# A prefetch hint for the closing branch of the six loops of a layered attention pipeline

## The chip, the cores and the metric

The kernel runs on one core of one Trainium2 chip. A core has five engines, each with a sequencer that reads its own stream of instructions: PE (TensorE, matrix products), DVE (VectorE), ACT (ScalarE), POOL (GpSimd) and SP (here: only DMA issues). The engines meet at semaphores. The metric is the device time of one execution in microseconds, as the median of several runs; smaller is better.

## The reference

The reference takes `x` and a context, each of 32 x 128 x 128 (32 sequences of 128 tokens of 128 numbers), and adds eight residual branches one after the other: four cross attentions and four feed-forward networks. The fourth branch is by far the largest. It is itself a stack of six layers, and each layer reads

```python
for i in range(DEPTH):          # DEPTH = 6
    x = attn_layer(shift_tokens(x), Wqkv[i], q_scale[i], k_scale[i], Wo[i]) + x
    x = ffn_layer(shift_tokens(x), ln_g[i], ln_b[i], W1[i], b1[i], W2[i], b2[i]) + x
```

`attn_layer` projects 128 numbers to queries, keys and values of 16 heads of 64, normalises and rotates queries and keys, attends within a band of 32 keys back, and projects back to 128. `ffn_layer` is a layer norm, a projection to 2 x 341, a gated GELU and a projection back.

## The kernel before

Everything stays in the core's on-chip memory; the eight branches are phases, one after the other. In each phase every engine has its own program, and the programs are tied together by semaphores alone. The change is in the phase `layer_stack` (L2067 on), which computes the six layers in one software pipeline.

The unit of work is one sequence of one layer: 6 x 32 = 192 of them. A *step* `m` brings sequence `m` into the pipeline and serves those that entered up to six steps ago: on PE it transposes the input of `m` (`turn_x`, L2614), projects it (`project`, L2646), makes scores for `m - 2` (`scores`, L2719 and L2725), transposes probabilities of `m - 4` and `m - 3` (`turn_probs`, L2756), multiplies them with the values of `m - 4` (`weighted_values`, L2776) and so on. Every fourth step is a *quad step*: it also does the feed-forward network of four sequences at once (`hidden`, L2827 and L2828; `ffn_output`, L2835). `turn_x` is the first matrix product of each step, so the starts of L2614 mark the steps of PE in the trace.

ACT evacuates matrix results from PSUM and does the exponentials (`evacuate_heads` L2318 is its first instruction in a step, `evacuate_probs` L2306 its last). DVE does the maxima (`maxima`, L2448, its first in a step), rotary products and sums (`sums_of_squares`, L2480, its last). POOL does the remaining element-wise work.

The order of the instructions on each engine is written out by hand in that engine's `step`. All four engines run the same driver, `layered_loop` (L2044 on). It goes through the layers in Python, so the code of each layer stands in the program by itself. Of a layer's 32 steps the first 8 (16 in layer 0) are written out one by one; the other 24 (16) are a loop on the chip, `eng.Fori` in L2060, with eight steps to a turn: three turns in layers 1 to 5 and two in layer 0. Each engine closes its own loop: it adds to its counter and compares and branches (shown as `ALU_OP` and `COMPARE_BRANCH` of L2060). There is no barrier between the engines there. So each engine meets 17 closing branches; 11 of them jump back and 6, one a layer, fall through into the next layer's written-out steps (after layer 5, into the steps that drain the pipeline). At the top of a turn stands one more register instruction of L2060, `FUSED_REGOPS` in the trace and `ISA` in the program's order, which makes the step number from the counter.

The other phases use `sequence_loop` (L73 on), whose loop stands in L87; it is not touched.

Of the kernel before, what the change touches and what calls it, by code (L numbers as in the profile page):

```python
# [2043 lines left out]
def layered_loop(eng, tiles, step):  # L2044


    total = LAYERS * tiles

    def edge(b):
        return 0 <= b < total  # L2050

    def inside(b):
        return True

    for layer in range(LAYERS):
        start = layer * tiles
        first = start + (8 if layer else 16)
        for m in range(start, first):
            step(m, m // QUAD, m % 8, edge, layer)
        with eng.Fori(0, (start + tiles - first) // 8) as i:  # L2060
            for k in range(8):
                step(8 * i + (first + k), 2 * i + (first + k) // QUAD, k, inside, layer)
    for m in range(total, total + 8):
        step(m, m // QUAD, m % 8, edge, LAYERS)


def layer_stack(nc, env, a):  # L2067
# [122 lines left out]
    with nc.Block() as block:  # L2190
# [31 lines left out]
        def _(pool):  # L2222
# [49 lines left out]
            def step(n, q, k, live, layer):  # L2272
# [15 lines left out]
                normalise(n - 4, u, 3, live)  # L2288
                normalise(n - 4, u, 2, live)
            layered_loop(pool, NB, step)  # L2290
            clear_stale(pool, env)

        @block.scalar
        def _(act):
# [92 lines left out]
            def step(m, q, k, live, layer):  # L2387
# [30 lines left out]
                evacuate_probs(m - 3, v, 1, 0, live)  # L2418
                evacuate_probs(m - 3, v, 1, 1, live)
            layered_loop(act, NB, step)  # L2420

        @block.vector
        def _(dve):
# [120 lines left out]
            def step(m, q, k, live, layer):  # L2544
# [44 lines left out]
                sines(m, u, 3, live)  # L2589
                sums_of_squares(m, u, 3, live)  # L2590
            layered_loop(dve, NB, step)

        @block.tensor
# [652 lines left out]
```

## Time and profile before

| | |
|---|---|
| median of 3 runs | 4495.72 us (4494.81 to 4501.11) |
| the profiled execution | 4496.44 us |
| its span, first to last instruction | 4494.6 us |
| busy: PE / DVE / ACT / POOL | 93% / 84% / 80% / 70% of the span |
| granted TensorE clock, mean over the span | 0.958 |

The profiled execution lasted 1.8 us longer than its span. PE is the busiest engine. The pipeline of six layers fills most of the span: the first closing branch of its loops starts at 903.4 us and the last at 3765.7 us.

### The profile page before, as it was taken

How to read it: one execution, taken by the hardware profiler on the slowest of the kernel's cores; microseconds unless marked ns; L12 is line 12 of the kernel's file. 1: busy time of each engine (PE TensorE's matmuls, PEld its weight loads, DVE VectorE, ACT ScalarE, POOL GpSimd, SP SyncE). 2: the span in 40 equal slices, each digit the busy share in tenths (PEclk: the TensorE clock that was granted, in tenths of full speed). 3: DMA queues.
4: the chain of work that ended last, by engine and by line, in shares of the span. 5: the costliest groups of instructions: out<-in, count | busy, mean ns of one | idle time of the engine just before them, and what ended most of it. 6: DMA issues, size and time to landing. Idle time of an engine off the chain costs nothing. (4 is left out here: it accounts for less than half of the span.)

```text
span 4494.6 us, 151390 instructions
## 1 busy us (share of the span) xinstructions
PE 4166.5 (93%) x51005; PEld 2759.3 (61%) x51005; DVE 3761.2 (84%) x9029; ACT 3599.0 (80%) x12939; POOL 3142.6 (70%) x4201
## 2 busy tenths in 40 slices
PE   6949999999999999999999999999999999677885
PEld 3426656666666666666666666666666666455543
DVE  4779989889889889889888889888889886688497
ACT  6938878888888888888888888888888887688335
POOL 2422288888879788889888788888888876444162
PEclk9969999999999999999999999999999999888886
DMA  2000000000000000000000000000000000000000
GB/s 63 0 21 1 0 8 2 2 3 16 13 3 2 3 21 8 3 3 9 14 8 3 3 12 12 8 3 3 16 12 3 3 3 2 1 0 0 29 1 19
DMA packets 38699, 37.87 MB, mean 8 GB/s; under 512 B 11382, under 2 KB 30068, under 8 KB 37748
## 3 DMA queue, kind: packets, MB, share of 16 engines
q1 hardware_dynamic: 38004, 28.97, 2.3%
q8 instruction: 391, 6.41, 0.6%
q14 instruction: 304, 2.49, 0.2%
HBM read 26.86 MB, written 2.10 MB: 6 GB/s over the span
## 5 line engine op out<-in xcount | busy, mean ns | idle before, releaser
L2326 ACT ACTIVATE stack_prob<-ps,stack_shift_by 128x128 f32<-128x128 f32 x3072 | 1078.7, 377 | 5.5 <-DVE stack_shift_by L2448 4.7
L2254 POOL TENSOR_TENSOR stack_qk<-stack_qk,stack_rsin 128x512 f32<-128x512 f32 x768 | 968.6, 1272 | 40.9 <-DVE stack_rsin L2473 40.9
L2261 POOL TENSOR_TENSOR stack_qk<-stack_qk,stack_inv 128x512 f32<-128x512 f32 x768 | 793.4, 1044 | 255.8 <-ACT stack_inv L2345 255.8
L2646 PE MATMUL ps<-local_wqkv,stack_xsT 128*128 128x512 f32 x1536 | 797.5, 601 | 7.1 <-DVE stack_vals L2496 3.0
L2268 POOL TENSOR_TENSOR stack_prob<-stack_prob,stack_rs 128x512 f32<-128x512 f32 x768 | 791.1, 1041 | 1.8 <-DVE stack_rs L2455 1.8
L2326 ACT ACTIVATION_READ_ACCUMULATOR stack_prob<-ps,stack_shift_by 128x1 f32 x3072 | 668.9, 218 | 0.0
L2448 DVE TENSOR_REDUCE stack_shift_by<-ps 128x4 f32<-128x512 f32 x768 | 524.3, 683 | 109.3 <-PE ps L2725 105.2
L2473 DVE TENSOR_TENSOR stack_rsin<-ps,stack_sin_t 128x256 f32<-128x256 f32 x1536 | 571.7, 413 | 0.0
L2462 DVE TENSOR_TENSOR stack_qk<-ps,stack_cos_t 128x512 f32<-128x512 f32 x768 | 525.2, 684 | 41.1 <-ACT stack_sq L2334 40.7
L2480 DVE TENSOR_REDUCE stack_ss<-stack_sq 128x8 f32<-128x512 f32 x768 | 514.0, 670 | 0.7 <-ACT stack_sq L2334 0.7
L2334 ACT ACTIVATE stack_sq<-ps 128x512 f32<-128x512 f32 x768 | 467.7, 609 | 50.8 <-PE ps L2646 43.9
L2306 ACT ACTIVATE stack_probT<-ps 128x512 f32<-128x512 f32 x768 | 427.4, 630 | 31.5 <-PE ps L2756 31.5
L2663 PE MATMUL ps<-local_wqkv,stack_xvT 128*128 128x512 f32 x768 | 433.4, 646 | 1.9 <-issue 1.6
L2776 PE MATMUL ps<-stack_probT,stack_vals 128*64 128x128 f32 x6144 | 425.6, 281 | 9.1 <-issue 7.0
L2776 PEld LDWEIGHTS ps<-stack_probT,stack_vals 128*64 128x64 f32 x6144 | 331.6, 138 | 165.7 <-issue 152.9
L2300 ACT ACTIVATE stack_qkT<-ps 128x512 f32<-128x512 f32 x384 | 230.9, 601 | 234.7 <-PE ps L2693 234.5
L2791 PE MATMUL ps<-local_wo,stack_oT 128*128 128x128 f32 x3072 | 389.0, 280 | 0.2 <-issue 0.2
L2791 PEld LDWEIGHTS ps<-local_wo,stack_oT 128*128 128x128 f32 x3072 | 361.2, 192 | 34.3 <-issue 24.5
L2646 PEld LDWEIGHTS ps<-local_wqkv,stack_xsT 128*128 128x128 f32 x1536 | 257.6, 191 | 179.0 <-issue 97.6
L2725 PE MATMUL ps<-stack_qkT 64*64 64x64 f32 (+1 forms) x12288 | 343.2, 232 | 0.0
L2725 PEld LDWEIGHTS ps<-stack_qkT 64*64 64x64 f32 x12288 | 311.1, 135 | 0.0
L2756 PEld LDWEIGHTS ps<-ident,stack_prob 64*128 64x128 f32 x6144 | 223.0, 139 | 94.8 <-issue 91.7
(342 smaller groups left out, 8601.7 us busy)
## 6 DMA issues: line engine op xcount, KB each, us to landing
local_wqkv<-L_ffn_Wqkv SPq DMA_DIRECT2D x30, 256.0 KB, 2.7
local_wo<-L_ffn_Wo SPq DMA_DIRECT2D x6, 512.0 KB, 4.5
out<-quantised_res SPq DMA_DIRECT2D x8, 256.0 KB, 2.3
local_w<-L_ffn_W SPq DMA_DIRECT2D x6, 341.0 KB
local_wqkv<-L_ffn_Wqkv SPq DMA_DIRECT2D x1, 1536.0 KB, 6.4
early_L_decay<-c_decay SPq DMA_DIRECT2D x1, 1024.0 KB, 10.7
local_w<-L_ffn_W SPq DMA_DIRECT2D x12, 64.0 KB
load_raw<-L_ffn_w SPq DMA_DIRECT2D x8, 64.0 KB, 2.0
```

What stands on the lines that cost most here:

```text
L2254: nc.gpsimd.tensor_tensor(qk[w][:, j, :, :], qk[w][:, j, :, :], rsin[j % 2][:, :, :], ALU.add).then_inc(rot_ready, 1)
L2261: nc.gpsimd.tensor_tensor(qk[w][:, j, :, :], qk[w][:, j, :, :], bcast(inv[:, w, 8 * j:8 * j + 8].unsqueeze(2), [P, 8, LH]), ALU.mult).then ...
L2268: nc.gpsimd.tensor_tensor(prob[w][:, g, :, :], prob[w][:, g, :, :], bcast(rs[:, w, HG * g:HG * g + HG].unsqueeze(2), [P, HG, P]), ALU.mult ...
L2326: last = nc.scalar.activation(prob[w][:, g, j, :], ps[:, 4 + g % 2, j * P:(j + 1) * P], ACT.Exp, bias=shift_by[:, w, h:h + 1], accum_out=s ...
L2448: nc.vector.tensor_reduce(shift_by[:, w, HG * g:HG * g + HG], bank, AX, ALU.max, negate=True).then_inc(shift_by_ready, 1)
L2462: nc.vector.tensor_tensor(qk[w][:, j, :, :], bank, bcast(cos_t[:, j // 2, :].unsqueeze(1), [P, 8, LH]), ALU.mult)
L2473: last = nc.vector.tensor_tensor(rsin[j % 2][:, :, o], bank[:, :, x], bcast(sin_t[:, j // 2, o].unsqueeze(1), [P, 8, 32]), ALU.mult)
L2480: nc.vector.tensor_reduce(ss[:, w, 8 * j:8 * j + 8, 0], sq[j % 2][:, :, :], AX, ALU.add).then_inc(ss_summed, 1)
L2646: nc.tensor.matmul(proj_bank(j), xsT[w][:, :], wqkv[:, 512 * j:512 * j + 512], start=True, stop=True).then_inc(proj_ready, 1)
L2725: last = nc.tensor.matmul(ps[part, 4 + p, j * P + keys.start:j * P + keys.stop], qkT[w][r, half, 0, j, part], qkT[w][r, half, 1, j, keys], ...
L2776: last = nc.tensor.matmul(PV[LH * p:LH * p + LH, j * P:(j + 1) * P], vals[w][:, LH * h:LH * h + LH], probT[w][:, 2 * half + p, j, :], star ...
L2791: last = nc.tensor.matmul(OUT[:, 0:P], oT[w][:, c, :], wo[:, c, :], start=c == 0, stop=c == 7)
```

## The change

Two arguments of the one line that opens the six loops:

```diff
--- before.py
+++ after.py
@@ -2057,7 +2057,7 @@
         first = start + (8 if layer else 16)
         for m in range(start, first):
             step(m, m // QUAD, m % 8, edge, layer)
-        with eng.Fori(0, (start + tiles - first) // 8) as i:
+        with eng.bass.Fori(0, (start + tiles - first) // 8, engines=[eng.engine], hint_back_edge=True) as i:
             for k in range(8):
                 step(8 * i + (first + k), 2 * i + (first + k) // QUAD, k, inside, layer)
```

`eng.Fori` was a short form of `eng.bass.Fori` for one engine. [...] Nothing else of the program's work is changed: no tile, no semaphore, no instruction moves past another.

On PE, around the entry of the loop of layer 1 (`stack_xsT` is the transposed input, `local_wqkv` the projection weights, `ident` the identity used to transpose; the branch row only enters the loop), before:

```order
L2835 MATMUL ps<-local_w2,XN 128x128 x12
L2646 MATMUL ps<-local_wqkv,stack_xsT1 128x512
L2060 UNCONDITIONAL_BRANCH
L2060 ISA
L47 REGISTER_ALU
L2614 MATMUL ps<-ident,stack_xin0 128x128
```

and now:

```order
L2835 MATMUL ps<-local_w2,XN 128x128 x12
L2646 MATMUL ps<-local_wqkv,stack_xsT1 128x512
L2060 UNCONDITIONAL_BRANCH
L2060 BRANCH_PREFETCH_HINT
L2060 ISA
L47 REGISTER_ALU
L2614 MATMUL ps<-ident,stack_xin0 128x128
```

One row has come in, as the first of the turn, ahead of the address arithmetic; the closing `COMPARE_AND_BRANCH`, some 360 such rows further down, jumps back to it.

On ACT, the same place as a difference (`stack_probT` holds transposed probabilities, `stack_oT` the heads' results):

```order
 L2306 ACTIVATE stack_probT0<-ps 128x8x64 x2
 L2060 UNCONDITIONAL_BRANCH
+L2060 BRANCH_PREFETCH_HINT
 L2060 ISA
 L2318 ACTIVATE stack_oT0<-ps 128x512
```

DVE and POOL get the same row at the same places: 6 new instructions on each of four engines, executed 17 times on each. SP's program is the same as before.

## Rows read from the trace of the kernel before

**Rows 1.** The page, part 1: busy time, share and count by engine.
```profile
PE 4166.5 (93%) x51005; PEld 2759.3 (61%) x51005; DVE 3761.2 (84%) x9029; ACT 3599.0 (80%) x12939; POOL 3142.6 (70%) x4201
```

**Rows 2.** Line L2060, whole span: engine's sequencer, ns min/median/max, first and last start.
```profile
L2060 PEldq COMPARE_BRANCH  x17: 79/3428/3830, 929.3 to 3762.1; - x17
L2060 DVEq COMPARE_BRANCH  x17: 55/63/63, 932.9 to 3765.7; - x17
L2060 ACTq COMPARE_BRANCH  x17: 40/45/45, 934.2 to 3765.6; - x17
```

**Rows 3.** The same line, 925 to 945 us: a branch taken in layer 0.
```profile
L2060 PEldq COMPARE_BRANCH  x1: 3472/3472/3472, 929.3 to 929.3; - x1
L2060 DVEq COMPARE_BRANCH  x1: 63/63/63, 932.9 to 932.9; - x1
L2060 ACTq COMPARE_BRANCH  x1: 45/45/45, 934.2 to 934.2; - x1
...
L2060 DVEq FUSED_REGOPS  x1: 99/99/99, 935.8 to 935.8; - x1
L2060 ACTq FUSED_REGOPS  x1: 68/68/68, 936.7 to 936.7; - x1
```

**Rows 4.** DMA queues, 929 to 935 us: packets, MB, share of 16 engines.
```profile
q8 instruction: 2, 0.03, 2.1%
```

**Rows 5.** PE timeline, same edge: start, us, line, work, idle before it.
```profile
931.00 1.02 PE L2646 MATMUL ps<-local_wqkv,stack_xsT 128*128 128x512 f32 x2
933.06 0.32 PE L2614 MATMUL ps<-ident,stack_xin 128*128 128x128 f32 x1 [1.04 <-issue]
```

**Rows 6.** ACT timeline: after the taken branch, and after one that fell through.
```profile
936.86 0.60 ACT L2318 ACTIVATE stack_oT<-ps 128x512 f32<-128x512 f32 x1 [1.62 <-issue]
...
1068.45 0.60 ACT L2318 ACTIVATE stack_oT<-ps 128x512 f32<-128x512 f32 x1
```

**Rows 7.** PE timeline, 1334 to 1352 us: after a taken branch of layer 1.
```profile
1334.07 0.68 PE L2756 MATMUL ps<-ident,stack_prob 64*128 64x64 f32 x15
1336.83 0.36 PE L2756 MATMUL ps<-ident,stack_prob 64*128 64x64 f32 x1 [2.08 <-issue]
```

**Rows 8.** PE timeline: starts of single steps, in pairs three steps apart.
```profile
977.34 0.27 PE L2614 MATMUL ps<-ident,stack_xin 128*128 128x128 f32 x1
1029.09 0.27 PE L2614 MATMUL ps<-ident,stack_xin 128*128 128x128 f32 x1
...
908.86 0.27 PE L2614 MATMUL ps<-ident,stack_xin 128*128 128x128 f32 x1
962.97 0.27 PE L2614 MATMUL ps<-ident,stack_xin 128*128 128x128 f32 x1
...
1851.80 0.27 PE L2614 MATMUL ps<-ident,stack_xin 128*128 128x128 f32 x1
1906.46 0.27 PE L2614 MATMUL ps<-ident,stack_xin 128*128 128x128 f32 x1
...
3465.60 0.27 PE L2614 MATMUL ps<-ident,stack_xin 128*128 128x128 f32 x1
3522.51 0.27 PE L2614 MATMUL ps<-ident,stack_xin 128*128 128x128 f32 x1
...
1309.51 0.27 PE L2614 MATMUL ps<-ident,stack_xin 128*128 128x128 f32 x1
1367.67 0.27 PE L2614 MATMUL ps<-ident,stack_xin 128*128 128x128 f32 x1
```

**Rows 9.** Windows of 16 us: busy us by engine, granted clock, DMA share, GB/s.
```profile
929.00:945.00 16.00, 14.57 (x187) 9.24 (x185) 10.13 (x25) 12.03 (x46) 9.79 (x12) 1.00 0.02 7
1063.00:1079.00 16.00, 15.47 (x208) 10.80 (x208) 12.83 (x34) 12.83 (x50) 11.27 (x14) 1.00 0.06 18
1329.00:1345.00 16.00, 12.77 (x119) 9.27 (x119) 6.33 (x14) 8.33 (x33) 6.36 (x8) 0.79 0.02 5
```

**Rows 10.** Waits, whole span: us in total, times, longest us.
```profile
POOL stack_qk L2261 <- ACT stack_inv L2345: 255.8, 192, 9.4
```

## The prediction

> **What bounds the kernel now.** I read the page first: PE is busy 93% of the span [rows 1], so PE bounds the pipeline wherever its sequencer keeps it fed, and a gain has to come from moments in which it does not. Since the change touches only closing branches, I then asked for the branch's own line. On PE the 17 compare-and-branch instructions take 79 ns at least and 3428 ns in the median [rows 2]. I went through the 17: the 11 that jump back take 3.35 to 3.83 us, the 6 that fall through about 80 ns. So a taken branch stops PE's sequencer for 3.4 us. On DVE and ACT the branch itself is recorded with about 60 and 45 ns [rows 2], but the first instruction behind it, the register operation at the top of the turn, starts 2.9 us (932.9 to 935.8) and 2.5 us (934.2 to 936.7) later [rows 3]. The wait is the same, only booked elsewhere. The DMA view says for what: between 929 and 935 us the instruction queue moved two packets of 16 KB [rows 4]. The code at the head of the loop is no longer in the engine and is fetched when the branch asks for it.
>
> How much of this reaches PE's array? The sequencer runs ahead: it met the branch at 929.3, while the last product of the turn ended at 932.02. That lead of 2.7 us hides most of the 3.4 us; PE then idles 1.04 us, released by "issue" [rows 5]. ACT meets the same wait later and idles 1.62 us; at a branch that falls through its next instruction has no idle time before it [rows 6]. In layers 1, 3 and 5 there is a second gap: 16 matrix products into the new turn PE idles 2.08 us, again on "issue" [rows 7]: the head of those loops lies close to the end of a fetched block, and the next block was not asked for before the first had arrived. There the granted clock of the 16 us window is 0.79 instead of 1.00, and PE completes 119 matrix products instead of 208 [rows 9].
>
> **What the edges cost in all.** I measure by the starts of PE's steps. Three steps of which the first is a quad step, without a jump, last 1029.09 - 977.34 = 51.75 us [rows 8]; the same stretch is 51.74 or 51.75 us in every layer. With a jump between the first and second step they last 54.11 us at least (962.97 - 908.86) and 54.66 at most (1906.46 - 1851.80) in layers 0, 2 and 4, five edges; and 56.91 (3522.51 - 3465.60) to 58.16 us (1367.67 - 1309.51) in layers 1, 3 and 5, six edges [rows 8]. So a short edge costs 2.4 to 2.9 us, a long one 5.2 to 6.4. The five short ones (2.4, 2.9, 2.6, 2.9, 2.5) make 13.3 us, the six long ones (6.4, 5.5, 6.2, 5.2, 5.2, 6.4) 34.9 us: 48.2 us in all. That is all there is to win, 1.07% of the time.
>
> **The change, part by part.**
>
> *The hint instruction.* 17 executions on each of four engines. The trace of before has no such instruction. Below: nothing, since the sequencers have a lead (2.7 us on PE [rows 5]). Above: each costs as much as the dearest register instruction in the rows, 99 ns on DVE [rows 3], uncovered: 17 x 0.1 = 1.7 us. It can't gain anything itself. I take 0.3 us, nearer to the covered end, because it stands where the lead is. If the cover were gone it would be the 1.7.
>
> *The short edges.* If the head block is asked for before the branch, the branch takes its 80 ns, PE's 1.04 us and ACT's 1.62 us vanish and DVE's top of the turn comes early enough to be hidden by the work queued there. The next thing that is late is nothing in particular: the step goes back to the 51.75 us form. Bounds: all 13.3 us saved, or, if the request starts only a little ahead of the branch, part of a wait left. PE's wait is 3.47 us against a lead of 2.7 [rows 3, 5], so a request that comes only 0.8 us earlier already ends PE's gap; ACT's needs 1.6 us.
>
> *The long edges.* Here the second block may still be asked for only after the jump. From the end of the branch to the next product took 1336.83 - 1333.4 = 3.4 us [rows 7] (the branch there started at 1330.0 and is one of those of 3.43 [rows 2]). With the hint the jump is made at 1330.1, so the second block is usable at 1333.5. Meanwhile PE has its lead of 2.7 us [rows 5], then the transposition of x (0.3 us) and 15 products of 0.68 us together [rows 7]: work until 1330.0 + 2.7 + 1.0 = 1333.7. The second gap is just covered. Its bounds: gone, or kept whole, in which case the six long edges still cost what they cost more than short ones, (34.9 / 6 - 13.3 / 5) = 3.1 us each, 19 us in all. I take it as covered, with 0.3 us left over at each of the 11 edges for things that don't come out so neatly: 3.3 us. The clock fell to 0.79 where PE idled 3.1 us within a few microseconds (1.04 and 2.08); at the short edge with 1.04 us it stayed at 1.00 [rows 9]. Without the gaps it should stay up.
>
> *POOL.* It waits up to 9.4 us for ACT in each step [rows 10]; whatever happens at its branches is covered.
>
> *The six exits.* A branch that is announced as taken and then falls through may find the wrong block loaded. Before, these cost nothing (80 ns, no idle on ACT [rows 2, 6]). Bounds: nothing, if the next block in sequence is loaded as well or is asked for as soon as the branch is decided; or one code wait per engine a little later. I take nothing, and make the other end a rival.
>
> **Sum.** Against the profiled execution: 4496.4 - 48.2 + 3.3 + 0.3 = 4451.8 us. That execution is 0.7 us over the median of the runs, so I forecast 4452 us, 1.0% faster. Its own range is 4446 (everything gone, with the scatter of the runs) to 4468 (the second gap of the long edges kept, 19 us less gained, less the 3.3 already counted).
>
> **Rivals.**
>
> *Exits that now pay.* For it: loaded code is scarce, since the head is lost after each turn, and a block fetched for the jump may take the place of the one that follows. Then at each exit PE, DVE and ACT meet a wait of 2.5 to 3.4 us [rows 3], not together as at an edge but each at its own block end. The nearest rows price one exit between a short edge (2.7 us on average) and a long one (5.8): six cost 16 to 35 us, and the time is 4468 to 4487; middle 4477. Against it: the prefetcher could ask for the right block as soon as the branch is decided, while the rest of the branch's own block is still being issued.
> [...]
>
> *The hint does nothing.* It stands a whole turn, some 132 us, ahead of the branch. If the request is made at once, the block is there anyway (it is the one being executed) and is lost again by the end of the turn; or the hint is dropped. Then the time is 4496 us, up to 4498 with the hint's own cost. [...]
>
> *Slower: the hint is acted on at once and displaces the next block.* The place is the first block end of each turn, on each engine: the prefetcher loads the head of the loop where it should load the block that follows, so the following block is fetched on demand. That adds a wait in each of the 17 turns, and the branches still wait. Its price is that of one such wait: 2.7 us (a short edge) to 3.1 (what the second wait adds on a long one), so 17 x 2.9 = 49 us, 4545 us. It decides once a fifth of it, 9 of the 49 us, reaches PE uncovered. Against it: nothing in the profile; for it only that the capacity is small.
>
> **How the numbers follow.** Forecast 0.65, paying exits 0.15, no effect 0.13, slower 0.07. A measurement of this kernel tells about 0.2% (9 us) from no change, so "within 0.2%" is 4487 to 4505. Forecast and nearly all of the paying exits lie below it: faster 0.79; no effect and the tail of the exits: 0.14; slower 0.07. A range that leaves out 2 in 10 goes from 4445 up through most of the exits' case to 4484.
>
> **What the profile after would show.** PE's compare-and-branch has a median near 80 ns and no record of 3 us; the register operation at the top of the turn on DVE and ACT follows its branch within 0.3 us; L2614 behind a jump has no 1.04 us on "issue"; the three-step stretches over a jump last 51.8 to 52.2 us; the clock is 1.00 behind the jumps of layer 1. Against the forecast: waits of "issue" some microseconds behind the six exits (first rival), records of 3.4 us as before (second), or new "issue" waits about one block into each turn (third). If a 2 us gap stays at the 16th product in layers 1, 3 and 5, the covering was misjudged.

## The result, and the profile after

| | before | changed |
|---|---|---|
| median, number of runs | 4495.27 us, 6 | 4471.07 us, 6 |
| lowest to highest | 4491.95 to 4501.11 | 4465.66 to 4474.36 |
| ratio to before, 95% interval | | 0.9943 (0.9931 to 0.9956) |
| profiled execution (span) | 4496.44 us (4494.6) | 4465.72 us (4463.9) |

The change makes the kernel 0.57% faster, some 25 us, where 44 us were forecast. Five later runs, run side by side with other kernels, gave 4465.93 us against 4495.89 (ratio 0.9936, 0.9922 to 0.9949). The profiled execution, against which the steps are checked below, gained 30.7 us; it is one of the two fastest of its six. The ratios of the first experiments leave out one execution of the kernel before that took 7477 us at a granted clock of 0.85.

**The branches.** The line of the closing branch in the changed kernel, whole span (columns as in [rows 2], to which the last three answer); the hint itself is new:

```profile
L2060 PEldq BRANCH_PREFETCH_HINT  x17: 35/36/50, 797.7 to 3596.0; - x17
L2060 PEldq COMPARE_BRANCH  x17: 88/362/1916, 930.1 to 3728.2; - x17
L2060 ACTq COMPARE_BRANCH  x17: 44/49/68, 933.6 to 3731.7; - x17
L2060 DVEq COMPARE_BRANCH  x17: 55/61/85, 933.7 to 3731.9; - x17
```

In layer 0 PE executes the hint at 797.7 us and meets the branch at 930.1, 132 us later. What it does is read from what changes with it: which code is asked for ahead of the branch and how long the branch takes (both below). That it announces the branch as taken is seen beside the hint that knows the exit.

No branch of PE takes 3.4 us any more; the six exits take 88 to 93 ns, the 11 jumps 0.36 us (layers 1, 3 and 5) or 1.6 to 1.9 us (layers 0, 2 and 4). The jump of layer 0, to be held against [rows 3]:

```profile
L2060 PEldq COMPARE_BRANCH  x1: 1797/1797/1797, 930.1 to 930.1; - x1
...
L2060 ACTq COMPARE_BRANCH  x1: 68/68/68, 933.6 to 933.6; - x1
L2060 DVEq COMPARE_BRANCH  x1: 85/85/85, 933.7 to 933.7; - x1
L2060 ACTq BRANCH_PREFETCH_HINT  x1: 31/31/31, 934.1 to 934.1; - x1
...
L2060 DVEq BRANCH_PREFETCH_HINT  x1: 39/39/39, 934.3 to 934.3; - x1
```

ACT and DVE go on 0.5 and 0.6 us after their branch instead of 2.5 and 2.9.

When is the announced block asked for? Queue q8 of the DMA view moves packets of 16 KB (391 with 6.41 MB in the whole span before). I take them for PE's code: PE's hint alone changes their number, to 386, and the hint on the other engines alone leaves it at 391. In the changed kernel one comes in layer 0 between 928.9 and 930.0 us, just ahead of the branch at 930.1, and one in layer 1 between 1320.0 and 1321.9 us, nearly 10 us ahead of the branch at 1330.7:

```profile
q8 instruction: 1, 0.02, 6.1%
```
```profile
q8 instruction: 1, 0.02, 3.1%
```

In both cases it is the only packet of that time, and the trace of before has one at nearly the same distance ahead of the same branches (0.8 and 10.0 us ahead now, 1.0 and 10.1 before). I read this so: the request is made when the block that holds the branch is entered, where before the next block in sequence was asked for (the late hint and the packet counts below bear on it); where the branch stands right behind that start, 1.8 us of it are left. PE's lead of 2.7 us covers those.

**The jumps.** Starts of PE's steps three apart, around the jump of layer 0 and the first of layer 1 (they answer to [rows 8]):

```profile
909.61 0.27 PE L2614 MATMUL ps<-ident,stack_xin 128*128 128x128 f32 x1
961.45 0.27 PE L2614 MATMUL ps<-ident,stack_xin 128*128 128x128 f32 x1
...
1310.25 0.27 PE L2614 MATMUL ps<-ident,stack_xin 128*128 128x128 f32 x1
1363.10 0.27 PE L2614 MATMUL ps<-ident,stack_xin 128*128 128x128 f32 x1
```

51.84 and 52.85 us, where there were 54.11 and 58.16. Over the 51.75 us without a jump the short ones now cost 0.1 us each, the long ones 1.1, 0.8, 1.1, 0.8, 0.4 and 0.4: 5.2 us instead of 48.2. The second gap of the long jump has shrunk, and the clock stays up; PE timeline, then the window that answers to the last of [rows 9]:

```profile
1334.63 0.28 PE L2756 MATMUL ps<-ident,stack_prob 64*128 64x64 f32 x2 [0.54 <-issue]
1335.07 1.09 PE L2776 MATMUL ps<-stack_probT,stack_vals 128*64 128x128 f32 x16 [0.16 <-issue]
```
```profile
1329.00:1345.00 16.00, 15.30 (x206) 10.71 (x207) 11.34 (x27) 13.58 (x52) 10.45 (x13) 1.00 0.02 4
```

0.7 us of idle time are left of 3.15; the granted clock is 1.00 instead of 0.79, and 206 products are done instead of 119.

**The exits.** Here something has come in. Waits of PE, DVE, ACT and POOL on "issue" (the engine stands idle and waits for nothing that the profile shows) of more than half a microsecond, in the 43 us around each exit: before there is none at any of the six. In the changed kernel there are one to three at each. Around the exit of layer 0 (1061.9 to 1105 us; us in total, times, longest):

```profile
PE ps L2693 <- issue: 2.1, 1, 2.1
...
POOL stack_xvT L2235 <- issue: 1.4, 1, 1.4
DVE stack_rsin L2473 <- issue: 1.2, 1, 1.2
```

and DVE behind the exit of layer 1, in the timeline:

```profile
1607.86 0.68 DVE L2462 TENSOR_TENSOR stack_qk<-ps,stack_cos_t 128x512 f32<-128x512 f32 x1
1610.29 0.76 DVE L2473 TENSOR_TENSOR stack_rsin<-ps,stack_sin_t 128x256 f32<-128x256 f32 x2 [1.75 <-issue]
```

That is 9.6 us behind DVE's branch, which had been quick. What an exit costs, I take from the eight steps that start with the last one before it; starts of L2614 around the exit of layer 1, in the kernel before and then in the changed one:

```profile
1585.87 0.27 PE L2614 MATMUL ps<-ident,stack_xin 128*128 128x128 f32 x1
...
1719.37 0.27 PE L2614 MATMUL ps<-ident,stack_xin 128*128 128x128 f32 x1
```
```profile
1576.64 0.27 PE L2614 MATMUL ps<-ident,stack_xin 128*128 128x128 f32 x1
...
1711.88 0.27 PE L2614 MATMUL ps<-ident,stack_xin 128*128 128x128 f32 x1
```

133.5 us have become 135.2. For layers 0 to 4 the five stretches were 667.8 us and are 676.1: the exits pay 8.3 us.

**The account** of the profiled span: jumps 48.16 to 5.21 us, -42.9; exits of layers 0 to 4, +8.3; from the last step of layer 5 to the pipeline's last instruction, 71.0 to 72.6 us, +1.6 (the sixth exit, with a new issue wait of 1.2 us on PE); the phases behind the pipeline, 682.0 to 683.5 us, +1.5; the first 16 steps, 237.6 to 238.8 us, +1.3; ahead of the pipeline -0.5. Together -30.7 us. The exits thus pay 9.9 us in all. The 1.5 and the 1.3 us are not the hint's as far as the traces show: the later phases last 681.1 to 684.7 us in the ten profiled executions, with and without hints, and the first 16 steps of the second profile of the changed kernel last 237.5 us.

### The profile page after: what moved, and what is told of

It reads as the page before. It is cut to its first block and busy times, and to the rows that moved or that the text cites. A ratio compares the mean times of both kernels' runs of the same rounds, so it can differ in the third digit from the quotient of the medians.

```text
span 4463.9 us, 151456 instructions
## 1 busy us (share of the span) xinstructions
PE 4153.5 (93%) x51003; PEld 2751.8 (62%) x51005; DVE 3762.2 (84%) x9029; ACT 3604.0 (81%) x12939; POOL 3147.1 (71%) x4201
```

## The experiments

The edits are shown against the changed kernel; the ratios are to the kernel before, run side by side with each. Its median was 4500.08 us beside the two partial hints, the first run of the hint that knows the exit and the aligned loop heads, and 4495.89 us beside the rest.

**Only PE's hint.**

```diff
-hint_back_edge=True
+hint_back_edge=eng.engine == mybir.EngineType.PE
```

> The hint on PE's six loops alone; DVE, ACT and POOL branch as before. Theory A (the waits at a jump lie in parallel, PE's is the one that counts most and ACT's and DVE's come after it): PE's two gaps (1.04 us, and 2.08 us in layers 1, 3, 5) go, ACT's fetch wait of about 2.5 us behind its branch stays and delays PE by 1 to 2 us at each of the 11 jumps, so the three-step stretches over a jump last 52.8 to 53.8 us; exits lose only PE's own wait, about 1 us each. Time about 4473 us. Rival B (PE alone is the bound, the other engines have slack): stretches of 51.8 us as in the changed kernel and cheaper exits, time 4460 or less.

Measured: 4475.95 us (4472.32 to 4478.08), ratio to before 0.9948 (0.9934 to 0.9961). The jumps cost 17.3 us in all, 1.0 to 3.0 each, the five exits 673.3 us. What is left at a jump, in ACT's timeline behind the jump of layer 0 (it answers to the first of [rows 6]):

```profile
935.38 0.60 ACT L2318 ACTIVATE stack_oT<-ps 128x512 f32<-128x512 f32 x1 [1.64 <-issue]
```

Theory A holds in the main: PE's hint alone earns 31 of the 43 us at the jumps, and ACT's wait behind its branch is still there. The two jumps of layer 5 cost 2.5 and 3.0 us, more than the 1 to 2 that were expected. What the other engines' hints add shows in the profiles alone, 12.1 us at the jumps, less 2.8 at the five exits; the times don't tell the two kernels apart (0.9948 against 0.9943 and, later, 0.9936).

**All but PE's hint.**

```diff
-hint_back_edge=True
+hint_back_edge=eng.engine != mybir.EngineType.PE
```

> The hint on DVE, ACT and POOL alone, none on PE. Theory A: PE's branch takes 3.4 us again and PE idles 1.0 us at the short jumps and 3.1 us at the long ones, with the clock drop there; little of 48 us is won, about 8 to 12 us, and some of it goes again at the exits of DVE and ACT: 4488 to 4495 us. Rival B (each engine's hint earns its own share of the 43 us): 4475 us or less.

Measured: 4496.91 us (4490.06 to 4500.52, 11 runs), ratio 0.9993 (0.9984 to 1.0002): no difference that can be told. The jumps cost 39.7 us and the five exits 673.5: 8.5 us won, 5.7 given back. That is a little above the range of theory A, and the kernel before, run beside it, was slower too (4500.08 us). The time of rival B (4475 or less) is out. PE's gap at the jump of layer 0 is as in [rows 5]:

```profile
932.27 0.32 PE L2614 MATMUL ps<-ident,stack_xin 128*128 128x128 f32 x1 [1.14 <-issue]
```

The two parts earn 31 and 8.5 us at the jumps, and all together 43. So the shares nearly add up, as rival B had it, though very unequal; only some 3.6 us come to light when no engine waits any more.

**A hint that knows the exit.** The loop is written out, and the hint takes a register that is 0 in all turns but the last and 1 in the last. What the two values announce is read from PE's branch records of this run: after a 0 the 11 jumps are as short as in the changed kernel (over all 17 records 362 ns in the median, 1852 at most; 362 and 1916 there), after a 1 the six exits take 83 to 88 ns and pay nothing. So 0 says taken and 1 not taken:

```diff
+        bass_.regs_alu(last, counter, count - 1, op=ALU.is_ge)
+        at = eng.mark_branch_hint_location(last[eng.engine])
         ...
-        with eng.bass.Fori(0, (start + tiles - first) // 8, engines=[eng.engine], hint_back_edge=True) as i:
+        with told_loop(eng, (start + tiles - first) // 8) as i:
```

> The hint takes its outcome from a register that is 0 (taken) in all turns but the last, and 1 (not taken) in the last; one more register instruction a turn. Theory A (the exits pay because the announced block is loaded in place of the next one): the issue waits behind the six exits (1.2 to 2.1 us on PE, DVE, ACT) go, the eight steps around an exit of layers 0 to 4 last 133.5 us as before the change instead of 134.5 to 135.9, the jumps stay at 51.9 to 52.9 us, and the time is about 12 us under the changed kernel: 4459 us. Rival B (the new waits come from where the blocks fall, since the hint shifts all code behind it by one place a layer): exits stay at about 135 us, time as the changed kernel, 4471. Rival C (a register's hint is not acted on): jumps cost 2.4 to 6.4 us again, 4496.

Measured: 4460.73 us (4456.75 to 4461.07, 4 runs), ratio 0.9909 (0.9894 to 0.9924). The five exits last 667.6 us, as before the change (667.8), and the jumps cost 6.0 us. None of the six exits has an issue wait of more than half a microsecond any more, and from the last step of layer 5 to the pipeline's end it is 71.1 us (71.0 before, 72.6 with the change). Theory A holds, B and C are out: with 12 more instructions on each engine the code behind lies at yet other places, and no exit pays.

The packets of PE's code queue over the whole span say the same more directly; before, changed, knowing hint:

```profile
q8 instruction: 391, 6.41, 0.6%
```
```profile
q8 instruction: 386, 6.32, 0.6%
```
```profile
q8 instruction: 380, 6.23, 0.6%
```

With the knowing hint there are 11 packets fewer than before, one for each jump: the block next in sequence, fetched for nothing before, is not fetched any more. The hint that always says "taken" has six more than that, one for each exit: there the block in sequence has to be fetched after all. At the exit of layer 1 the new one starts 1.3 us behind PE's branch, where before and with the knowing hint none starts for 4.8 us. PE's hint alone gives 386, the hint on the others alone 391. So on PE the announced block is fetched in place of the next one. The other instruction queue, q14, falls from 304 packets (before, and with PE's hint alone) to 241 (changed, and with the hint on the others alone) and 233 (knowing hint); it doesn't tell DVE, ACT and POOL apart, and for each of these only its waits show what its hint does.

Beside the changed kernel on one chip:

> The kernel whose hint is taken from a register and says not taken on the last turn, once more, beside the changed kernel on one chip. Theory A: 8 to 13 us faster than the changed kernel, 4457 to 4463 us, exits of 133.5 us again. Rival B (the first result was scatter): no difference from the changed kernel.

Measured: 4455.14 us (4454.58 to 4456.85), ratio 0.9912 (0.9899 to 0.9926), 2 us below what was expected, and

> The changed kernel once more, on the same chip as the others of this call, since its six times spread over 9 us (4465.7 to 4474.4). Theory A: 4465 to 4475 us, jumps 5 us in all, exits of layers 0 to 4 at 134.5 to 135.9 us. Rival B (the profile that was looked at was a lucky one): jumps or exits that differ by more than 5 us in sum.

4465.93 us (4464.32 to 4467.68) for the changed kernel, with 5.4 us at the jumps and 677.5 us at the exits (one exit, of layer 4, at 136.8 us, above the 135.9 expected). The five times of the one all lie below the five of the other; the medians differ by 10.8 us. The exit of layer 1 in the better kernel:

```profile
1572.30 0.27 PE L2633 MATMUL ps<-ident,stack_xin 128*128 128x128 f32 x1
...
1705.82 0.27 PE L2633 MATMUL ps<-ident,stack_xin 128*128 128x128 f32 x1
```

133.5 us again. The hint does what it did before at the jumps (line L2059 is the branch there):

```profile
L2059 PEldq COMPARE_BRANCH  x17: 83/362/1961, 928.5 to 3718.9; - x17
```

**Loop heads on a block's first slot, no hint.**

```diff
-hint_back_edge=True
+head_slot={eng.engine: 0}
```

> No hint; the head of each of the loops is placed on the first slot of a fetch block, on every engine, at the price of at most one taken branch into each loop. Theory A (the long jumps of layers 1, 3, 5 are long because the head lies close to a block's end and a second block is missing at once): all 11 jumps become short, 2.4 to 2.9 us, the 2.08 us gap at the 16th product and the clock drop go, six times 3.1 us = 19 us are saved, less up to 6 entries of 1 to 3 us each: 4478 to 4490 us. Rival B (odd layers are long for another reason, e.g. the parity of their buffers or the weight loads): 5.2 to 6.4 us stay in layers 1, 3, 5, time 4496 or more.

The argument `head_slot` of the same loop call puts the head of the loop there; each engine then has 23 compare-and-branch records instead of 17, the six new ones at the entries.

Measured: 4485.28 us (4484.36 to 4486.61), ratio 0.9965 (0.9952 to 0.9979). All 11 jumps are short now, 2.3 to 2.7 us, 27.1 us in all instead of 48.2. The first jump of layer 1, three steps apart, and the clock around it:

```profile
1312.05 0.27 PE L2614 MATMUL ps<-ident,stack_xin 128*128 128x128 f32 x1
...
1366.32 0.27 PE L2614 MATMUL ps<-ident,stack_xin 128*128 128x128 f32 x1
```
```profile
1325.00:1341.00 16.00, 14.79 (x155) 9.95 (x153) 9.22 (x17) 9.22 (x27) 7.87 (x10) 1.00 0.02 4
```

54.27 us instead of 58.16, at full clock; from 1331.5 to 1347.5 us, a stretch that starts 1 us ahead of PE's branch as the last one in [rows 9] does, the granted clock is 1.00 too. So the odd layers were slow for where their heads lay. The price is at the entries: the eight steps around each of the six entries, five before and three behind, last 805.4 us in all instead of 796.3, 1.5 us an entry.

**No loops.** All steps are written out:

```diff
-        first = start + (8 if layer else 16)
-        for m in range(start, first):
+        for m in range(start, start + tiles):
             step(m, m // QUAD, m % 8, edge, layer)
-        with eng.bass.Fori(0, (start + tiles - first) // 8, engines=[eng.engine], hint_back_edge=True) as i:
-            for k in range(8):
-                step(8 * i + (first + k), 2 * i + (first + k) // QUAD, k, inside, layer)
```

> The six loops are gone: all 32 steps of each layer are written out, so there is no jump and no exit, and no hint. Theory A (all that the jumps cost is the fetch of code that a prefetcher in sequence can't foresee): the 48 us of the 11 jumps go and no exit pays; the written-out steps carry more waits, and in the kernel before they last 14.5 instead of 14.4 us, three plain ones in four over 136 steps: about 8 us. Time 4496 - 48 + 8 = 4456 us, between 4450 and 4464. Rival B (streaming all code costs more than looping, since every block is new): above 4471, with issue waits all along.

Measured: 4457.95 us (4457.54 to 4464.52), ratio 0.9920 (0.9907 to 0.9934). The eleven stretches cost 2.2 us in all and the exits nothing to speak of (668.3 us); theory A holds. Three steps without a jump last 51.9 to 52.0 us instead of 51.75. Whether that is the reading of ever new code or the waits that the written-out steps carry was not separated, but both together are a few us. It is no faster than the loop with the knowing hint.

**A late hint.** The hint stands at the head of the turn's last step, always as taken; the loop is again written out:

```diff
-        with eng.bass.Fori(0, (start + tiles - first) // 8, engines=[eng.engine], hint_back_edge=True) as i:
+        with late_loop(eng, (start + tiles - first) // 8) as (i, announce):
             for k in range(8):
+                if k == 7:
+                    announce()
```

> The hint stands at the head of the last of the eight steps, about 23 us before the branch, instead of at the head of the turn; always taken. Theory A (the announced block is asked for when the sequencer enters the block that holds the branch): PE, whose blocks last about 9 us, does as in the changed kernel, branch records of 0.36 and 1.8 us. ACT and DVE, whose blocks last up to 30 us, may enter the branch's block before the hint in some layers and then wait 2.5 to 3 us at the jump as in the kernel before. Time 4471 to 4482 us. Rival B (the request is made when the hint is executed): PE's branches take 80 ns or the block is lost again; no branch record near 1.8 us, and ACT and DVE profit in every layer; 4460 us.

Measured: 4465.39 us (4457.87 to 4467.30), ratio 0.9931 (0.9918 to 0.9945). The time lies between the two theories, below the range of A and 5 us above B, and doesn't decide; the records do. PE's branch records are 88 / 362 / 1997 ns and its code queue has 386 packets, both as with the hint 110 us earlier, which speaks for theory A. So does DVE in layers 1, 3 and 5: it waits again as before the change, which fits if it had entered the branch's block before the hint came, 23 us ahead of the branch. (The blocks of ACT and DVE last even longer than the 30 us of the expectation, which was an estimate: in the kernel without loops ACT, DVE, POOL and SP have 24,226 recorded instructions to 188 packets of q14 from 600 to 3700 us, 129 to a packet, and 129 last 36 us at ACT's rate and 47 at DVE's. The packets for DVE can't be told from those for ACT and POOL, so the moment itself is not shown.) Its branch and the register operation behind it (lines L2057 and L2054 there):

```profile
L2057 DVEq COMPARE_BRANCH  x1: 68/68/68, 1331.7 to 1331.7; - x1
```
```profile
L2054 DVEq FUSED_REGOPS  x1: 85/85/85, 1334.8 to 1334.8; - x1
```

3.1 us, where PE and ACT of the same layer wait 0.4. I had expected this to cost 5 to 15 us, and there I was wrong: the jumps cost 5.8 us in all, no more than with all hints in time, and the exits 671.5 us. Those of layers 1 and 3 last 133.6 us as before the change and have no issue wait of half a microsecond, which fits a DVE that announces nothing wrong there. A DVE that comes 3 us late while PE and ACT are in time is covered.

## Why the prediction was right, and what it missed

The direction was right and the mechanism at the jumps held, but the gain was little more than half of what was forecast, and 4471 lies above the forecast's own range of 4446 to 4468. It lies inside the range that was given in the end only because that was stretched over most of the paying exits, which had a chance of 0.15: for the number, that was luck. (The five later runs, 4465.9, lie in the forecast's own range, at its upper end.)

*What the jumps cost:* 48.2 us, from the starts of PE's steps. The kernel without loops (2.2 us left) and the one with aligned heads show from two sides that this is the price of the jumps and nothing else.

*The short jumps:* forecast as won but for 0.3 us each; measured 0.1 us left. Their working holds to the detail: PE's request comes only some 1.7 us earlier than the jump would have asked (the branch takes 1.80 us instead of 3.47), a wait of 1.8 us stays, and the lead hides it.

*The long jumps:* second gap "just covered", 0.3 us left each; measured 0.4 to 1.1, 4.7 us in six. Forecast for all 11 was 3.3 us left, measured 5.2. The step was right, 0.3 us of reserve was optimistic: two more things had to be paid from it, the 0.36 us of an announced jump, for which I had taken 0.08, and less work than I had counted behind the lead: the transposition and the products that were at hand lasted 0.7 us (1333.40 to 1334.10 in the changed kernel) and not 1.0.

*The hint instruction:* 31 to 39 ns in the median in place of the 99 ns taken as upper end; covered, as said: three steps without a jump still last 51.74 us.

*The clock:* stays at 1.00 behind the jumps of layer 1, as said.

*The exits:* this is the step that failed. The prediction says "Before, these cost nothing ... I take nothing, and make the other end a rival". They cost 8.3 us in layers 0 to 4 and, with the sixth, 9.9. That rival was priced from the cost of jumps, 2.7 to 5.8 us an exit, which was too much: 1.7 us an exit were measured (0.8 to 2.3). I take it that the engines' waits come at different times there and most are partly covered; no run tests this by itself. So the outcome is the forecast and the first rival together: the jumps give what the forecast says and the exits take back about a quarter. I treated them as exclusive where nothing excludes that both hold. What the rival supposed does happen: on PE the announced block is fetched in place of the next one. The knowing hint and the packet counts (391, 386, 380) show it: it changes nothing but what is announced in the last turn, and the exits are free again. How much loaded code PE keeps, the traces bound from two sides. In the kernel without loops PE has 256 recorded instructions to a packet (86,754 to 339 from 600 to 3700 us). In the kernel before, a turn of the later two-step loops of L87 has 535 (3947.6 to 3968.5 us), more than two packets' worth, and q8 moves no packet; the second turn of layer 1 has 3542 (1333.4 to 1468.6 us), and q8 moves 15; there the head is asked for anew at the jump (1.0 us behind the branch at 1330.0 and 0.9 behind the one at 1468.6).

*The two other rivals:* out. The hint acts though it stands a whole turn ahead (132 us on PE in layer 0), and no turn has a new wait at its first block end: the eight steps around each loop's entry, with the first block end of the first turn, last 132.7 us as before.

*The rest of the difference:* 4452 was forecast, the profiled run took 4465.7: 9.9 us are the exits, 1.5 the later phases, 1.9 the jumps, 1.3 the first 16 steps, less 0.8 elsewhere. The median of the first six runs, 4471, lies another 5 us higher; the five later ones on another occasion have 4465.9. What moves single executions by 5 us was not looked into.

## What to carry to other kernels

Look up the closing branches by name and take the price of a jump from the starts of steps, not from the branch's record: the same kind of wait showed as a long branch on PE (3.4 us), as a late next instruction on DVE and ACT (2.9 and 2.5 us), and as a second gap where the loop's head lay near a block's end (2.08 us). A hint that always says "taken" paid 1.7 us at each exit here, and with three turns to a loop a third of the branches is announced wrongly; let it know the last turn, or write the loop out. And fix the bounding engine first: its hint alone earned 31 of 43 us at the jumps, the hints on the other three alone 8.5, of which the exits took 5.7 back.

## What the runs showed of the hardware that was not expected

- The packet of code that PE asks for ahead of a branch stands at nearly the same distance from it with and without the hint (0.8 and 1.0 us in layer 0, 10.0 and 10.1 in layer 1); the hint only chooses which block is asked for (391, 386 and 380 packets). A hint that comes too late seems to be of no use (DVE with the late hint in layer 1: 3.1 us from its branch to the register operation behind it, 0.4 with the hint in time).
- An announced jump of PE whose block is there takes 0.36 us, against 0.08 us for a branch that falls through and 3.4 us for one not announced.
- Short loops needed no hint here: the two-step loops of the other phases (L87) jump in 0.2 us on PE before and after the change (208 ns in the median in both); before:

```profile
L87 PEldq COMPARE_BRANCH  x55: 67/208/243, 84.0 to 4483.4; - x55
```

- In layers 1, 3 and 5, where the loop's head lay near the end of a block, a jump cost 5.2 to 6.4 us instead of 2.4 to 2.9, and with the idle time the granted clock fell to 0.79 in 16 us; with the head on a block's first slot these six jumps went from 5.8 us to 2.5 on average, at a clock of 1.00 behind the first jump of layer 1.
